# A four-layer graph network: five 256-wide operations of GpSimd replaced by four on VectorE

### What does this kernel compute?

```python
x = layernorm(x + relu(cat(x, adj @ x / deg) @ W.T))                      # layer 0
h = layernorm(relu(Dn * (H @ (Be * (H.T @ (x @ W1.T)))) + b1), gamma, beta) # layer 1, 512 wide
y = Dn * (H @ (Be * (H.T @ (h @ W2.T)))) + b2                             # H = (adj != 0)
x = layernorm(x + (y + x))                                                # hence 2x + b2 + ...
x = layernorm(x + adj @ (x @ W + b) / adj.sum(-1))                        # layer 2, = x + b + ...
x = layernorm(x + elu(softmax(masked leaky scores) @ (x @ W3)))           # layer 3
```

### Which lines change?

Before, the base of layer 1's residual, 2 x1 + b2 + rowsum * (w2 beta), took one operation of ScalarE (`base_beta`) and three of GpSimd (`base_bias`, `base_double`, `base_sum`); the ELU sum took one of ScalarE (`relu_elu`) and one of GpSimd; the bias of layer 2 took one of GpSimd. After, each of them is on VectorE: `beta_bias` and `base_sum` (scale and add in one operation each), `elu_sum` (maximum and add, reading PSUM) and `l2_bias`. They stand near the end of VectorE's step. The order of all that remains is unchanged. Declarations of tiles and semaphores are left out of the diff.

```diff
--- before.py
+++ after.py
@@ -105,9 +105,7 @@
         hn = sb("hn", [P, 2, H])
         sh_hi = sb("sh_hi", [P, 2, HT * P], F32R)
         sh_lo = sb("sh_lo", [P, 2, HT * P], F32R)
-        base_a = sb("base_a", [P, 2, F])
-        base_b = sb("base_b", [P, 2, F])
-        base_c = sb("base_c", [P, 2, F])
+        bias_row = sb("bias_row", [P, 2, F])
         base = sb("base", [P, 2, F])
         y1 = sb("y1", [P, 2, F])
         x2 = sb("x2", [P, 2, F])
...
@@ -539,7 +533,7 @@
 
             def l3_product(b, k):
                 made(pe, ax3_kept, b, k)
-                freed(pe, relu_h_ready, b, k, 1)
+                freed(pe, elu_x_ready, b, k, 1)
                 product(bank_l3, ax3_t[:, k % 2], wl3, KT, l3_done)
 
             def step(b, k):
...
@@ -622,14 +616,6 @@
                 freed(act, conv2_done, b, k)
                 act.activation(sh_hi[:, k % 2], bank_sh[:], ACT.Copy).then_inc(sh_rounded, 1)
 
-            def base_beta(b, k):
-                pair_made(act, dn_rowsum_ready, b, k)
-                if first(b, k):
-                    act.wait_ge(rows_kept, 1)
-                freed(act, base_b_ready, b, k)
-                act.activation(base_a[:, k % 2], w2_beta_row[:], ACT.Copy,
-                               scale=dn_rowsum[:, k % 8:k % 8 + 1]).then_inc(base_a_ready, 1)
-
             def keep_ax(b, k):
                 made(act, ax_done, b, k)
                 freed(act, l2_done, b, k)
...
@@ -651,11 +637,6 @@
                 made(act, l3_done, b, k)
                 freed(act, y_ready["l3"], b, k)
                 act.activation(exp_h[:, k % 2], bank_l3[:, 0:F], ACT.Exp).then_inc(exp_ready, 1)
-
-            def relu_elu(b, k):
-                made(act, l3_done, b, k)
-                freed(act, elu_x_ready, b, k)
-                act.activation(relu_h[:, k % 2], bank_l3[:, 0:F], ACT.Relu).then_inc(relu_h_ready, 1)
 
             def root(n):
                 return WIDTH[n] ** -0.5
...
@@ -694,7 +675,6 @@
                                bias=shift_std[:, r:r + 1]).then_inc(normed["l3"], 1)
 
             def step(b, k):
-                stage(base_beta, b, k, 4)
                 stage(variance, b, k, 2, "l0")
                 stage(round_sh, b, k, 4)
                 stage(keep_ax, b, k, 5)
...
@@ -716,7 +696,6 @@
                 stage(shift_l3, b, k, 7)
                 stage(exp_elu, b, k, 6)
                 stage_group(edge_weights, b, k, 0)
-                stage(relu_elu, b, k, 6)
                 stage(norm_l3, b, k, 7)
                 stage(means, b, k, 1, "l0")
 
...
@@ -863,7 +842,7 @@
             def l0_norm(b, k):
                 made(dve, rstd_ready["l0"], b, k)
                 freed(dve, sx_done, b, k)
-                freed(dve, base_c_ready, b, k)
+                freed(dve, base_ready, b, k)
                 norm_apply("l0", x1[:, k % 2], b, k)
 
 
...
@@ -885,6 +864,26 @@
                                          in1=b1_row[:], op0=ALU.mult, op1=ALU.add)\
                     .then_inc(u_ready, 1)
 
+            def beta_bias(b, k):
+
+                s = k % 8
+                pair_made(dve, dn_rowsum_ready, b, k)
+                freed(dve, base_ready, b, k)
+                if first(b, k):
+                    dve.wait_ge(rows_kept, 1)
+                dve.scalar_tensor_tensor(out=bias_row[:, k % 2], in0=w2_beta_row[:],
+                                         scalar=dn_rowsum[:, s:s + 1], in1=b2_row[:],
+                                         op0=ALU.mult, op1=ALU.add).then_inc(bias_row_ready, 1)
+
+            def base_sum(b, k):
+                r = k % 2
+                made(dve, bias_row_ready, b, k)
+                made(dve, normed["l0"], b, k)
+                freed(dve, y_ready["l1b"], b, k)
+                dve.scalar_tensor_tensor(out=base[:, r], in0=x1[:, r], scalar=2.0,
+                                         in1=bias_row[:, r], op0=ALU.mult, op1=ALU.add)\
+                    .then_inc(base_ready, 1)
+
             def l1a_norm(b, k):
                 made(dve, rstd_ready["l1a"], b, k)
                 freed(dve, sh_done, b, k)
...
@@ -914,6 +913,12 @@
                 norm_apply("l1b", x2[:, k % 2], b, k)
 
 
+            def l2_bias(b, k):
+                r = k % 2
+                made(dve, normed["l1b"], b, k)
+                freed(dve, y_ready["l2"], b, k)
+                dve.tensor_tensor(x2_b[:, r], x2[:, r], bl2_row[:], ALU.add).then_inc(x2_b_ready, 1)
+
             def l2_residual(b, k):
                 r = k % 2
                 made(dve, l2_done, b, k)
...
@@ -989,6 +994,15 @@
                 freed(dve, ax3_done, b, k)
                 dve.tensor_scalar(att_t[:, r], p_att[:, r], inv_att[:, r:r + 1], None, ALU.mult)\
                     .then_inc(att_ready, 1)
+
+            def elu_sum(b, k):
+
+                r = k % 2
+                made(dve, exp_ready, b, k)
+                made(dve, normed["l2"], b, k)
+                freed(dve, y_ready["l3"], b, k)
+                dve.scalar_tensor_tensor(out=elu_x[:, r], in0=bank_l3[:, 0:F], scalar=0.0, in1=x3[:, r],
+                                         op0=ALU.max, op1=ALU.add).then_inc(elu_x_ready, 1)
 
             def l3_residual(b, k):
 
...
@@ -1033,8 +1047,12 @@
                 stage_once(keep_rows, b, k, 4)
                 stage(conv1_bias, b, k, 3)
                 stage(leaky, b, k, 6)
+                stage(beta_bias, b, k, 4)
+                stage(elu_sum, b, k, 7)
+                stage(l2_bias, b, k, 5)
                 stage(l3_residual, b, k, 7)
                 stage(masked, b, k, 6)
+                stage(base_sum, b, k, 4)
 
             for c in range(KT):
                 split_w0(c)
...
@@ -1087,45 +1105,6 @@
                 pool.tensor_tensor(xt_lo[:, r], xt_in[:, k // GROUP % 2, k % GROUP],
                                    xt_hi[:, r].bitcast(F32), ALU.subtract).then_inc(xt_split, 1)
 
-
-            def base_bias(b, k):
-                r = k % 2
-                made(pool, base_a_ready, b, k)
-                freed(pool, base_ready, b, k)
-                if first(b, k):
-                    pool.wait_ge(late_loads, 16 * LATE)
-                pool.tensor_tensor(base_b[:, r], base_a[:, r], b2_row[:], ALU.add)\
-                    .then_inc(base_b_ready, 1)
-
-            def base_double(b, k):
-                r = k % 2
-                made_for_plain(pool, normed["l0"], b, k)
-                freed(pool, base_ready, b, k)
-                pool.tensor_scalar(base_c[:, r], x1[:, r], 2.0, 0.0, ALU.mult, ALU.add)\
-                    .then_inc(base_c_ready, 1)
-
-            def base_sum(b, k):
-                r = k % 2
-                made(pool, base_b_ready, b, k)
-                made(pool, base_c_ready, b, k)
-                freed(pool, y_ready["l1b"], b, k)
-                pool.tensor_tensor(base[:, r], base_b[:, r], base_c[:, r], ALU.add)\
-                    .then_inc(base_ready, 1)
-
-            def elu_sum(b, k):
-
-                r = k % 2
-                made(pool, relu_h_ready, b, k)
-                made(pool, normed["l2"], b, k)
-                freed(pool, y_ready["l3"], b, k)
-                pool.tensor_tensor(elu_x[:, r], relu_h[:, r], x3[:, r], ALU.add)\
-                    .then_inc(elu_x_ready, 1)
-
-            def l2_bias(b, k):
-                made(pool, normed["l1b"], b, k)
-                freed(pool, y_ready["l2"], b, k)
-                pool.tensor_tensor(x2_b[:, k % 2], x2[:, k % 2], bl2_row[:], ALU.add)\
-                    .then_inc(x2_b_ready, 1)
 
             def step(b, k):
                 if first(b, k):
...
@@ -1137,16 +1116,11 @@
                 stage_begun(stage, split_xt, b, k, 1)
                 stage(add_eps, b, k, 5, "l1b")
                 stage(power, b, k, 5, "l1b")
-                stage(elu_sum, b, k, 7)
-                stage(l2_bias, b, k, 5)
-                stage(base_bias, b, k, 4)
                 stage(add_eps, b, k, 2, "l0")
                 stage(power, b, k, 2, "l0")
                 stage_begun(stage_group, scale_group, b, k, 1)
-                stage(base_sum, b, k, 4)
                 stage_group(scale_edges, b, k, 0)
                 stage(add_eps, b, k, 7, "l3")
-                stage(base_double, b, k, 2)
                 stage(power, b, k, 7, "l3")
             split_xt(0, 0)
             run(step)

...
```

More of the change, by code:

```diff
@@ L130, in build @@
         exp_h = sb("exp_h", [P, 2, F])
-        relu_h = sb("relu_h", [P, 2, F])
         elu_x = sb("elu_x", [P, 2, F])
@@ L220, in build @@
         conv2_done = sem("conv2_done")
-        base_a_ready = sem("base_a_ready")
-        base_b_ready = sem("base_b_ready")
-        base_c_ready = sem("base_c_ready")
+        bias_row_ready = sem("bias_row_ready")
         base_ready = sem("base_ready")
@@ L242, in build @@
         exp_ready = sem("exp_ready")
-        relu_h_ready = sem("relu_h_ready")
         elu_x_ready = sem("elu_x_ready")
```

### What does the profiler show before the change?

One profiled execution on the slowest core, in us unless ns is written; L12 is line 12 of the kernel. 1 busy time (PEld: TensorE's weight loads), 2 busy tenths in 40 slices (PEclk: granted clock), 3 DMA queues, 4 the chain that ended last, 5 costly groups with the idle time before them and its releaser, 6 DMA issues. The chain is left out here.

```text
span 685.6 us, 16742 instructions
## 1 busy us (share of the span) xinstructions
PE 632.7 (92%) x3668; PEld 531.2 (77%) x3668; DVE 627.5 (92%) x2049; ACT 548.7 (80%) x2069; POOL 541.4 (79%) x1059
## 2 busy tenths in 40 slices
PE   4999999899999999999999999999999999999862
PEld 3778888787887888788788888878888887888751
DVE  4889999999999999999999999999999999999882
ACT  3668888788888888898888888888788888888863
POOL 2477978888797888979788897888889788887752
PEclk9999999999999999999999999999999999999996
DMA  8230212012121111212111221210122120000000
GB/s 289 100 108 2 78 63 72 17 53 77 64 79 62 37 43 63 77 63 79 63 25 54 63 78 64 78 63 14 65 64 79 62 79 31 6 14 32 2 32 31
DMA packets 18098, 41.55 MB, mean 61 GB/s; under 512 B 4304, under 2 KB 4816, under 8 KB 18000
## 3 DMA queue, kind: packets, MB, share of 16 engines
q1 hardware_dynamic: 18000, 40.48, 18.1%
HBM read 32.05 MB, written 8.42 MB: 59 GB/s over the span
## 5 line engine op out<-in xcount | busy, mean ns | idle before, releaser
L485 PE MATMUL bank_l<-wl,ax_t 128*128 128x256 f32 x512 | 133.2, 383 | 3.9 <-ACT ax_t L636 2.0
L1062 POOL TENSOR_TENSOR rstd_l<-var_eps_l,minus_half 128x1 f32<-128x1 f32 x192 | 111.9, 583 | 5.6
L485 PEld LDWEIGHTS bank_l<-wl,ax_t 128*128 128x128 f32 x512 | 96.8, 191 | 21.0 <-ACT ax_t L648 3.0
L744 DVE TENSOR_SCALAR x<-y,mean_var_l,rstd_l 128x256 f32<-128x256 f32 x128 | 90.7, 709 | 3.5 <-POOL rstd_l L1062 3.4
L1055 POOL TENSOR_TENSOR var_eps_l<-mean_var_l,eps_col 128x1 f32<-128x1 f32 x192 | 42.7, 222 | 55.6 <-ACT squares_l L677 45.7
L456 PE MATMUL bank_conv<-w_hi,sh_hi 128*128 128x256 f32 x256 | 70.4, 308 | 11.9 <-DVE sh_lo L897 11.4
L642 ACT ACTIVATE p_att<-em_att,nm_att 128x128 f32<-128x128 f32 x64 | 25.7, 402 | 60.0 <-DVE nm_att L978 60.0
L1127 POOL TENSOR_TENSOR x_b<-x,bl_row 128x256 f32<-128x256 f32 x64 | 46.8, 731 | 29.0 <-DVE x L744 29.0
L479 PE MATMUL bank_sh<-adj_sb,hn 128*128 128x128 f32 x512 | 68.2, 276 | 0.0
L677 ACT ACTIVATE squares_l<-y,shift_l 128x256 f32<-128x256 f32 x128 | 64.3, 503 | 2.1
L456 PE MATMUL bank_conv<-w_hi,z_hi 128*128 128x512 f32 x128 | 61.2, 478 | 4.0 <-DVE z_lo L874 3.3
(11 more groups left out here) (120 smaller groups left out, 2108.4 us busy)
## 6 DMA issues: line engine op xcount, KB each, us to landing
x_in<-in_x_nodes SPq DMA_DIRECT2D x16, 512.0 KB, 5.4
out_x<-out_st SPq DMA_DIRECT2D x16, 512.0 KB, 3.0
xt_in<-in_x_feats SPq DMA_DIRECT2D x15, 512.0 KB, 4.6
a_in<-in_adj_rows SPq DMA_DIRECT2D x16, 256.0 KB, 4.1
at_in<-in_adj_cols SPq DMA_DIRECT2D x16, 256.0 KB, 4.4
deg_row<-degrees_dram SPq DMA_DIRECT2D x15, 256.0 KB, 4.3
w_raw<-in_w_t SPq DMA_DIRECT2D x2, 512.0 KB, 6.2
w_raw<-in_w_t SPq DMA_DIRECT2D x2, 256.0 KB, 3.1
```

The lines of the kernel that those rows point to most:

```text
L485: mm = pe.matmul(psum[:, 0:F], chunk(stationary, c), w[:, c], start=(c == 0), stop=(c == n - 1))
L744: dve.tensor_scalar(dst, Y[n][:, r], mean_var[n][:, r, 0:1], rstd[n][:, r:r + 1], ALU.subtract, ALU.mult).then_inc(normed[n], 1)
L1062: pool.tensor_tensor(rstd[n][:, r:r + 1], var_eps[n][:, r:r + 1], minus_half[:], ALU.pow).then_inc(rstd_ready[n], 1)
```

### How fast was the old version?

| | before |
|---|---|
| median of 3 runs | 688.29 us |
| profiled execution, its own time | 687.42 us |
| its span in the trace | 685.6 us |
| granted TensorE clock, mean | 0.988 |
| busy TensorE / VectorE / ScalarE / GpSimd | 632.7 / 627.5 / 548.7 / 541.4 us |
| instructions VectorE / ScalarE / GpSimd | 2049 / 2069 / 1059 |

### Faster or slower?

The kernel now needs 3.4% more time.

| | before | after |
|---|---|---|
| median (4 runs each) | 689.62 us | 712.56 us |
| lowest to highest | 685.47 to 691.63 us | 706.43 to 714.16 us |
| ratio after / before | | 1.0338, 95% interval 1.026 to 1.0416 |
| profiled execution, its own time / span | 687.42 / 685.6 us | 706.43 / 704.6 us |
| busy TensorE / VectorE | 632.7 / 627.5 us | 615.6 / 646.7 us |

The kernel is 3.4% slower. Two further executions of the new kernel took 716.19 and 717.71 us and are not in the table, and one of the kernel before, beside the last two experiments, took 1544.9 us for a reason that is not known.

What follows compares the result with a forecast made beforehand. VectorE was taken to bound the kernel: 1.4 us added minus 0.85 given back is 0.55 us for each of 64 graphs, 35 us; 688 + 35 - 1 (drain) = 722 us, range 704 to 740 us.

Steps and rivals of the forecast that it cites:

- VectorE sets the pace: Long middle: VectorE, busy 96.22 us between 300 and 400 us, almost never waits; TensorE waits for it; 10.15 us a graph.
- What GpSimd and ScalarE give up is worth nothing by itself, but GpSimd holds VectorE: 3.4 us of GpSimd's work and two ScalarE operations removed, neither engine waited for; GpSimd holds VectorE 1.2 us a graph.
- Four operations cost about 1.4 us a graph: Four 128x256 operations added to VectorE, next instruction 0.34 us after the start of one like them: about 1.4 us a graph.
- the new operations would be held too: On VectorE: rstd, xt_lo and s_rhs, which GpSimd keeps, will now hit the new operations too; no separate size given.
- 0.85 us is given back: Of an estimated 1.2 us a graph that GpSimd holds VectorE in e_att and three norms, 0.85 us comes back.
- The drain: At the kernel's end, the ELU sum loses its hop through GpSimd, worth 1 to 2 us; 1 us was subtracted.
- The norm of layer 2 stays held: On VectorE: GpSimd keeps rstd, xt_lo and s_rhs, which will still hit the second x, one of two held 0.32 us.
- TensorE, busy for 97 of 100 us, forbids a much shorter time: Against the faster case of 10.05 us a graph and 682 us: TensorE's own 97 us of 100 forbids much less.

Runs made afterwards that it cites:

- the last two experiments: Kernel before with four further VectorE operations on constant rows, read by nobody: 864.62 us; kernel before with GpSimd's addition base_bias left out: 661.69 us.

### Why was the prediction right, and which term of it missed in size?

722 us were forecast, and 712.56 were measured. The main cause: VectorE sets the pace, and its row of operations for one graph grew from 10.12 to 10.46 us. The four operations that moved there take 1.51 us of it. GpSimd, relieved of five, no longer holds as many of VectorE's other operations, which gives back 1.16 us net. ("Holds": an operation of VectorE that has started ends only about when GpSimd's, which began before it, does.) 64 graphs times 0.35 us are 22 us. The medians differ by 22.9 us and the two profiled executions by 19.0.

- VectorE sets the pace: right. With one GpSimd addition left out of the kernel before, a single VectorE operation (e_att, 128 attention scores in each partition) lost 0.54 us of its step, a graph 0.49 us, and the kernel went from 690.9 to 661.7 us. It is not the whole: 0.11 of the 0.35 us is VectorE's own wait for z_hi, ScalarE's part of a split made from TensorE's products.
- What GpSimd and ScalarE give up is worth nothing by itself, but GpSimd holds VectorE: right. With the five GpSimd operations left out and nothing added, ScalarE's two kept, the kernel took 624.7 us instead of 688.7; e_att, junk (a product summed for the attention scores) and the norm of layer 1 fell from 810, 503 and 605 ns to 277, 415 and 405. With five such operations put back into the new kernel, on constant data and read by nobody, it took 859.0 us instead of 712.6. ScalarE's two were not left out alone. The kernel before with four VectorE operations added, which keeps them, took 864.6 us, 5.6 more than the new kernel with GpSimd's five put back, which lacks them.
- Four operations cost about 1.4 us a graph: 1.51 us. Two take the 0.34 us of the estimate, the one with a scale from a column (bias_row) takes 0.40, and x_b 0.44. That the new operations would be held too is true of x_b alone, in 5 of 50 graphs, for 1.2 to 1.3 us each, beside GpSimd's scaling of edges (an_t).
- 0.85 us is given back: this is the mis-sized term; 1.16 us came back. The four operations that the estimate counted, e_att and three norms, gave 0.93: e_att 0.54 (it had been held against 0.41 us, the time for 256 columns, and alone takes 0.28 for its 128), the norms of layers 0 and 1 0.24 and 0.21, and that of layer 2 minus 0.06. So the 0.85 is near for these, in part because errors cancel. Left out were the two junk operations (0.18), the operations of groups and pairs (0.17, of which deg_ratio 0.14), hn, the 512-wide norm of layer 1 (0.07), and all others (0.04). Against them stand 0.11 us in em_att, also beside an_t, and 0.11 of waiting for z_hi. So 0.35 us a graph was left instead of 0.55, 22 us instead of 35.
- The drain, 1 us off (from an estimate of 1 to 2 that no row showed): from the last sh_lo to the end the profiled execution got 0.5 us shorter.
- The norm of layer 2 stays held: right. GpSimd kept xt_lo, and this norm's step went from 0.67 to 0.72 us.
- TensorE, busy for 97 of 100 us, forbids a much shorter time: wrong, and without effect on the number. With the GpSimd operations left out TensorE got through a graph in 9.04 us, where its busy time of before comes to 9.75 us a graph (481.78 us in 500, at 10.115 us a graph). Busy time hid the slack, as matmuls overlap: the eight matmuls into bank_sh take 0.28 us each in both kernels, but from start to start they filled 1.21 us of a graph before and 0.90 there.

The rival that looks best in the new profile, TensorE's wait of 1 us a graph for sh_lo (the low part of a split) behind the four operations, is a part of the price and not all of it. With three of them moved behind sh_lo that wait fell from 56.7 to 13.1 us in 500, and the kernel took 700.8 us: 11.8 of the 22.9 us came back, and it was still 1.5% slower than before. The graph lost 0.18 us, as much as VectorE's wait for z_hi did, while the changes in what is held nearly cancelled.

Who holds whom fits what the Trainium skill states on the page "SBUF — State Buffer", section "Who interferes with whom": VectorE and GpSimd share a pair of ports as an exclusive lock, for which a VectorE instruction contends if it has two SBUF inputs or runs in a two-port mode. For wide operations the trace agrees: e_att, both of whose inputs are in SBUF, stands until just after base_b ends (0.82 us beside 0.73), and u, the 512-wide operation that reads PSUM and one SBUF row, takes 0.73 to 0.75 us beside GpSimd's x_b in the kernel before and the same without it in the new one. For GpSimd's operations on one column it does not: by that rule e_att would be held by rstd_l, inside which it starts in the new kernel, and it takes 0.27 to 0.28 us there in all of 50 graphs. (Spans of GpSimd are rough in a profile.)

The order in which the parts were taken matters. Four VectorE operations alone cost 174 us (864.6 against 690.9), the removal alone gains 64 us (624.7 against 688.7), and both together cost 23 us. The sum of steps is no sum of independent parts, because each shift brings other operations beside each other, and in the runs with the longest rows (12.9 and 13.0 us a graph) TensorE's waits and its lower clock, 0.90 in the mean, came in. What the clock alone costs there was not measured.

### What carries over to other kernels?

An operation that is slow only in one place of a step (here 0.82 us for 128 elements, where 256 elements take 0.41) is a sign that it may stand beside a GpSimd operation; look at the other engine's timeline before pricing a move. To move GpSimd's work onto a VectorE that is the bottleneck returns what it held, but pays at least the full step of each operation; to do away with the GpSimd operation, even one that hardly anybody waits for, returns what it held and pays nothing. Price such a move in steps from start to start, and look for who else will come to stand beside the operations that remain.

### What did the runs show that was not expected?

- TensorE's granted clock fell behind its longest waits. In the kernel before with four operations added, TensorE waited 2.2 us for sh_lo in the mean of the graphs (84.4 us, 39 times), and up to 2.9; stretches of 0.50, the 1.2 GHz level, followed, in which the same product took 0.41 us instead of 0.28. In the new kernel the waits are 1.0 us in the mean and 2.0 at most, and the mean clock of 100 to 600 us is 1.00. The Trainium skill's page "TensorE: Matmul & The Clock Gate", Part 1, states that the gate sets the array's clock by how busy the array has been recently; the trace agrees, as the fall follows the idle stretch.
- Behind its longest wait the new kernel loses the clock too, once between 100 and 600 us (start, duration, in brackets the idle time before; then the window of 246 to 248 us):

```profile
241.04 1.53 POOL L1091 TENSOR_TENSOR an_t<-at_in,deg_row 128x512 f32<-128x512 f32 x1 [0.51 <-DMA deg_row<-degrees_dram]
241.12 1.74 DVE L920 TENSOR_TENSOR x_b<-x,bl_row 128x256 f32<-128x256 f32 x1
...
244.65 0.39 PE L450 MATMUL bank_conv<-w_hi,sh_hi 128*128 128x256 f32 x1 [2.02 <-DVE sh_lo L896]
...
248.92 0.42 DVE L853 TENSOR_TENSOR z_lo<-bank_agg,z_hi 128x256 fp32r<-128x256 f32 x1 [1.63 <-ACT z_hi L605]
```

```profile
246.00:248.00 2.00, 2.00 (x11) 2.00 (x11) 1.29 (x5) 0.98 (x3) 1.55 (x5) 0.50 0.00 0
```

  One held operation goes a long way here: GpSimd's an_t holds x_b, sh_lo comes late, TensorE waits 2.02 us and then runs at 0.50, and VectorE waits 1.63 us for z_hi. This execution, the fastest of six, had a mean clock of 0.989; the five others had 0.972 to 0.983 and took 711.75 to 717.71 us. More such stretches would fit that, but no trace of these was kept, so it is not shown.
- A GpSimd operation on one column did not hold VectorE: e_att took 0.28 us at 314.59 in the new kernel, inside the 0.55 us of rstd_l from 314.38.
